# A linear-attention tail in another order: last inversion at once, merges among solves, projections later

## The chip, the cores and the metric

One Trainium2 chip, 8 cores. Each core computes one half (128 tokens) of one of four rows of the batch; the program is the same on all. The metric is the device time of the slowest core in us.

## The reference

A transformer-like block of six parts with residuals around them: a ternary-weight feed-forward, softmax attention, the ternary feed-forward again, a feed-forward with FP4 weights, gated linear attention (a delta rule in chunks), and an FP4 feed-forward at the end. The change is in the linear attention. For a head h and the tokens of a chunk it computes

```
A   = -(k_beta k^T * decay) * strict          # strictly lower triangular
Tm  = inverse(I - A)
u   = Tm v_beta ;  kcd = Tm (k_beta * exp(g))
v_new = u - kcd S ;  out = (q * exp(g)) S + (q k^T * decay) v_new
S'  = S * exp(g_last) + (k * exp(g_last - g))^T v_new
out = out * rsqrt(mean(out^2) + eps) * norm_w * silu(z) ;  x += out W_out^T
```

There are 32 value heads with 16 key heads, all of width 128.

## The kernel before

The linear attention goes in 16 **units** of one key head and its two value heads (h = 0, 1). A core's 256 tokens are two tiles of 128: OTHER (the half before) and OWN. So each unit has four 128x128 systems to invert and one state to hand from OTHER to OWN; no unit needs anything of another.

A unit runs through three classes. **Front** makes q, k, v, gate z, decays and the four systems. The **inversion**: the systems go to HBM, the 16x16 diagonal blocks of two units (a group, `Diagonals`) come back with one system's block in each of 64 partitions, GpSimd inverts them in four pieces (`invert(0..3)`, L1114 to L1125), they go to HBM and back (`store`, `load_inverses`), and GpSimd's `spread` (L1154) lays them out. **Middle** merges blocks to 32, 64 and 128 (levels 4, 5, 6): `merge_z` (TensorE, L1209 and L1213), `mask_z` (VectorE, L1272 and L1277), `merge_w` (TensorE, L1230, L1235, L1240), `keep_inv` (ScalarE, L1252, L1257, L1262). **Back** does, in this order, `solve_other` (L1296), `scale_vs`, `new_state` (L1303), `keep_state`, `read_state` (L1311), `right_side` and `scale_qs` (VectorE, L1398, L1407), `solve_own` (L1319), `scale_v`, `attend` (L1328), `out1` (L1418), `out_squares` (ScalarE, L1380), `variance` (L1423), `root` (GpSimd, L1439), `normal` (VectorE, L1431), `turn_out` (L1338), `keep_onT` (L1390) and `out_proj` (L1351), which adds to one bank over all 16 units.

A loop runs the classes of different units interleaved. Behind it each engine has a list of its own, written out by hand: `tensor_last`, `scalar_last`, `vector_last`, `gpsimd_last`, and the end of `transfers` for SP. Each engine takes its list strictly in order. From unit 12 on there are two **lanes** with buffers, banks and semaphores of their own: units 12 and 14 are in the first, 13 and 15 in the second. When the lists begin, units 11 to 15 have merges left, units 9 to 15 have parts of Back left, and the last group (units 14 and 15) is not inverted. Weights of `out_proj` come through two buffers by the unit's parity; units 12 and 13 borrow others. The load of `w_out` for unit u over 13 waits for `out_proj` of u - 4 (`op` at u - 3). When the last projection is done, VectorE adds it to x (L1933), and the last feed-forward follows.

## Time and profile before

| | us |
|---|---|
| median of 3 runs (lowest, highest) | 486.98 (486.46, 488.88) |
| the profiled execution | 484.19 |
| its span, slowest core (core 2) | 482.4 |
| spans of the 8 cores | 478.0 to 482.4 |
| TensorE busy | 372.0 (77%) |
| VectorE busy | 305.4 (63%) |
| ScalarE busy | 221.8 (46%) |
| GpSimd busy | 169.2 (35%) |

In the profile the engines are PE (TensorE's matmuls), PEld (its weight loads), DVE (VectorE), ACT (ScalarE), POOL (GpSimd) and SP. An arrow in brackets at the end of a row, with a time, is how long the engine was idle before that work and what it waited for. The names of tiles are those of the space they lie in: inverses and systems in arena, GpSimd's small systems in tern, roots and variances in softmax_space, the second lane's buffers in w_mix.

### The profile page before, as it was taken

How to read it: one execution, taken by the hardware profiler on the slowest of the kernel's cores; microseconds unless marked ns; L12 is line 12 of the kernel's file. 1: busy time of each engine (PE TensorE's matmuls, PEld its weight loads, DVE VectorE, ACT ScalarE, POOL GpSimd, SP SyncE). 2: the span in 40 equal slices, each digit the busy share in tenths (PEclk: the TensorE clock that was granted, in tenths of full speed). 3: DMA queues.
4: the chain of work that ended last, by engine and by line, in shares of the span. 5: the costliest groups of instructions: out<-in, count | busy, mean ns of one | idle time of the engine just before them, and what ended most of it. 6: DMA issues, size and time to landing. Idle time of an engine off the chain costs nothing. (4 is left out here: it accounts for less than half of the span.)

```text
span 482.4 us, 10805 instructions; the slowest of 8 cores (478.0 to 482.4 us)
## 1 busy us (share of the span) xinstructions
PE 372.0 (77%) x4126; PEld 291.7 (60%) x4126; DVE 305.4 (63%) x822; ACT 221.8 (46%) x577; POOL 169.2 (35%) x365
## 2 busy tenths in 40 slices
PE   0285896746674577886999999999999888876955
PEld 0174675534543456674778777887777677654734
DVE  1778899985935458875767778877778432222232
ACT  1530642743141434524566575666666464234323
POOL 3301205001331402483818446383664816030020
PEclk9997756697968588887998999999999785657676
DMA  7884000000000033435241523424321141020000
GB/s 217 264 176 141 0 0 2 2 0 0 1 0 1 1 84 105 115 117 117 92 96 45 137 94 104 123 83 92 122 46 32 45 102 40 0 44 26 0 1 12
DMA packets 47555, 32.32 MB, mean 67 GB/s; under 512 B 28176, under 2 KB 39952, under 8 KB 47504
## 3 DMA queue, kind: packets, MB, share of 16 engines
q1 hardware_dynamic: 46736, 29.07, 22.0%
q0 software_dynamic: 624, 2.23, 2.2%
q8 instruction: 33, 0.54, 0.5%
q10 hardware_dynamic: 144, 0.33, 0.3%
q14 instruction: 18, 0.15, 0.1%
HBM read 26.06 MB, written 5.57 MB: 66 GB/s over the span
## 5 line engine op out<-in xcount | busy, mean ns | idle before, releaser
L979 DVE SCALAR_TENSOR_TENSOR cod<-bank,taps,cod 128x128 f32<-128x128 f32 x192 | 74.1, 441 | 17.5 <-ACT cod L935 16.9
L862 PE MATMUL bank<-xnT,w_mix 128*128 128x256 f32 (+1 forms) x256 | 59.0, 382 | 3.5 <-DVE cod L979 3.5
L862 PEld LDWEIGHTS bank<-xnT,w_mix 128*128 128x128 f32 x256 | 46.9, 209 | 10.2 <-issue 4.2
L935 ACT ACTIVATE cod<-bank,taps 128x128 f32<-128x128 f32 (+1 forms) x64 | 24.9, 445 | 33.9 <-PE bank L862 26.2
L1123 POOL TENSOR_TENSOR tern<-tern,arena 64x14 f32<-64x14 f32 (+6 forms) x112 | 31.4, 280 | 8.8
L1120 POOL TENSOR_TENSOR arena<-tern 64x14 f32<-64x14 f32 (+6 forms) x112 | 30.2, 270 | 8.1
L1025 DVE SCALAR_TENSOR_TENSOR arena<-bank,softmax_space,act_s 128x128 f32<-128x128 f32 x64 | 18.0, 344 | 18.5 <-PE bank L926 18.5
L378 POOL TENSOR_SCALAR rstd<-mv 128x1 f32<-128x1 f32 x11 | 2.4, 220 | 76.5 <-DVE mv L354 76.5
L1439 POOL TENSOR_TENSOR softmax_space<-softmax_space,power 128x2 f32<-128x2 f32 x16 | 11.1, 694 | 49.9 <-DVE softmax_space L1423 33.4
L1277 DVE COPY arena<-bank 32x128 f32<-32x128 f32 (+1 forms) x48 | 16.1, 336 | 18.3 <-PE bank L1213 16.8
L1257 ACT ACTIVATE arena<-bank 32x128 f32<-32x128 f32 (+1 forms) x48 | 14.4, 300 | 28.0 <-PE bank L1235 20.7
L1042 POOL TENSOR_TENSOR softmax_space<-softmax_space,power 128x2 f32<-128x2 f32 x16 | 11.2, 703 | 44.4 <-DVE softmax_space L996 44.4
L1252 ACT ACTIVATE arena<-bank 32x256 f32<-32x256 f32 x64 | 23.9, 373 | 6.4 <-PE bank L1230 5.2
L389 PE MATMUL bank<-consts,xn 128*128 128x128 f32 x22 | 5.3, 381 | 26.4 <-DVE xn L364 26.4
L1213 PE MATMUL bank<-arena 32*32 32x32 f32 (+1 forms) x384 | 20.3, 217 | 4.3 <-ACT arena L1252 3.1
L1213 PEld LDWEIGHTS bank<-arena 32*32 32x32 f32 (+1 forms) x384 | 16.2, 128 | 12.3 <-ACT arena L1252 7.6
L1037 POOL TENSOR_TENSOR hid<-softmax_space 128x384 f32<-128x384 f32 x16 | 15.3, 953 | 21.8 <-DVE softmax_space L987 21.2
L537 PE MATMUL bank<-xh,tern 128*128 128x256 f16 x64 | 18.1, 316 | 4.9 <-DVE tern L2106 3.8
L1235 PE MATMUL bank<-arena 32*32 32x32 f32 (+1 forms) x384 | 20.6, 219 | 1.4 <-DVE arena L1277 1.3
L1235 PEld LDWEIGHTS bank<-arena 32*32 32x32 f32 (+1 forms) x384 | 16.4, 129 | 8.0 <-issue 3.9
L475 POOL TENSOR_TENSOR cod<-arena,half 128x2048 bf16<-128x2048 f32 x2 | 7.3, 3642 | 36.7 <-issue 36.7
L389 PEld LDWEIGHTS bank<-consts,xn 128*128 128x128 f32 x22 | 3.3, 188 | 27.9 <-DVE xn L364 16.8
(247 smaller groups left out, 1013.0 us busy)
## 6 DMA issues: line engine op xcount, KB each, us to landing
w_mix<-in_w_mix SPq DMA_DIRECT2D x16, 512.0 KB, 3.6
w_z<-in_w_z SPq DMA_DIRECT2D x16, 256.0 KB, 2.7
systems<-arena SPq DMA_DIRECT2D x16, 256.0 KB, 3.5
w_out<-in_w_out SPq DMA_DIRECT2D x14, 256.0 KB, 3.9
arena<-in_w_up SPq DMA_DIRECT2D x1, 1024.0 KB, 9.7
arena<-in_w_gate SPq DMA_DIRECT2D x1, 1024.0 KB, 12.4
arena<-in_w_down SPq DMA_DIRECT2D x1, 1024.0 KB, 14.8
arena<-in_up POOLq DMA_DIRECT2D x1, 1024.0 KB, 14.4
```

What stands on the lines that cost most here:

```text
L537: mm = pe.matmul(ps[:, j * W:(j + 1) * W], w[:, k, e * P:(e + 1) * P], part[:, k, columns(n)], start=(k == 0 and part is xh), stop=(k == D ...
L862: mm = pe.matmul(bank[pair][:, j * T + first:(j + 1) * T], w_mix[u % 2][:, k, c * P:(c + 1) * P], xnT[:, k, first:T], start=(k == 0), stop ...
L935: act.activation(cv[:, dst], bank[c // 2][:, src], ACT.Copy, scale=taps[:, u, c, TAPS - 1:TAPS]).then_inc(s["tap"], 1)
L979: dve.scalar_tensor_tensor(cv[:, dst], bank[c // 2][:, src], taps[:, u, c, TAPS - 1 - shift:TAPS - shift], cv[:, dst], ALU.mult, ALU.add). ...
L1025: dve.scalar_tensor_tensor(sysT[r][:, q, :], bank[2][:, t * 256:t * 256 + P], factor[r][:, GCN, t, h:h + 1], dec[:, q, :], ALU.mult, ALU.m ...
L1037: pool.tensor_tensor(sq[:, :], kq[self.r][:, :], kq[self.r][:, :], ALU.mult).then_inc(s["sq"], 1)
L1120: finished(pool.tensor_tensor(step, a[:, j * SMALL + j + 1:(j + 1) * SMALL].unsqueeze(2).to_broadcast(shape), xi[:, j, 0:j].unsqueeze(1).t ...
L1123: finished(pool.tensor_tensor(xi[:, j + 1:, 0:j], xi[:, j + 1:, 0:j], step, ALU.add))
L1213: mm = pe.matmul(bank[self.z_bank][odd, at], system[even, odd], self.inv[even, g, 1, h, even], start=True, stop=True)
L1235: mm = pe.matmul(bank[self.w_bank][even, q * w:(q + 1) * w], z[odd, q, :], invT[odd, odd], start=True, stop=True)
L1252: act.activation(self.inv[rows, :, :, :, rows].rearrange("p g k h c -> p (g k h) c"), bank[self.w_bank][rows, 0:8 * 2 * w].rearrange("p (n ...
L1277: dve.tensor_copy(zm[self.lane][level][odd, :, :], z[odd, :, :]).then_inc(self.s["zm"], 1)
```

## The change

Only the lists behind the loop change; no instruction is added to an engine or taken from it, except for two waits.

- GpSimd runs `invert(0..3)` of the last group at once, with root(10) and root(11) behind it, then the spread, then the other roots.
- TensorE's merges of units 14 and 15 stand among the solves of 12 and 13, with the ScalarE and VectorE work that goes with them; before, they stood behind attend(12) with only turn_out(12) and out_proj(12) among them.
- `out_proj` of 11, 12 and 13 moves behind read_state(15); those of 9 and 10 move back a little too.
- SP loads `w_out` of unit 11 behind the store and load of the inverses.
- `turn_out` waits for the unit's bank to be read, and `normal` for the on buffer to be turned, which the order implied before.

The diff, with the list of ScalarE left out (it follows TensorE's new order: keep_inv of 14 and 15 among scale_vs, keep_state and scale_v of 12 and 13; keep_onT(12) behind scale_v(15)):

```diff
--- before.py
+++ after.py
@@ -1334,6 +1334,8 @@
                     pe.wait_ge(self.s["on"], 2 * self.k + 2)
 
                     pe.wait_ge(s["nv"], 2 * min(u + LAST_LAG - SYSTEM_LAG, NK))
+                    if u > NK - LAST_LAG:
+                        pe.wait_ge(self.s["onT"], self.k)
                     for h in range(2):
                         mm = pe.transpose(bank[self.turn][:, h * P:(h + 1) * P], on[self.lane][:, h, :], ident)
                     mm.then_inc(self.s["oturn"], 1)
@@ -1426,6 +1428,8 @@
                 def normal(self, dve):
                     u, r = self.u, self.r
                     dve.wait_ge(self.s["rms"], self.k + 1)
+                    if u > NK - LAST_LAG:
+                        dve.wait_ge(self.s["oturn"], self.k)
                     dve.wait_ge(s["zg"], u + 1)
                     for h in range(2):
                         dve.scalar_tensor_tensor(on[self.lane][:, h, :], osb[self.lane][:, h, :], rms[self.lane][:, h:h + 1],
@@ -1625,12 +1629,12 @@
                 last = Diagonals(NK // GROUP - 1)
                 Front(NK - 1).store_systems(sp)
                 last.load(sp)
-                for u in (10, 12, 13, 11):
+                for u in (10, 12, 13):
                     load("w_out", u)
                 last.store(sp)
                 last.load_inverses(sp)
-                load("w_out", 14)
-                load("w_out", 15)
+                for u in (11, 14, 15):
+                    load("w_out", u)
 
             front = {NK - 1: Front(NK - 1)}
             middle = {u: Middle(u) for u in range(NK - 5, NK)}
@@ -1639,118 +1643,114 @@
             def tensor_last(pe):
                 middle[11].merge_z(pe, 5)
                 middle[13].merge_z(pe, 4)
-                back[10].solve_own(pe)
                 middle[11].merge_w(pe, 5)
                 middle[13].merge_w(pe, 4)
+                middle[11].merge_z(pe, 6)
+                back[10].solve_own(pe)
+                middle[11].merge_w(pe, 6)
+                middle[13].merge_z(pe, 5)
                 back[10].attend(pe)
-                back[9].turn_out(pe)
-                middle[11].merge_z(pe, 6)
-                middle[13].merge_z(pe, 5)
-                back[9].out_proj(pe)
-                middle[11].merge_w(pe, 6)
                 middle[12].merge_z(pe, 4)
                 middle[13].merge_w(pe, 5)
+                back[11].solve_other(pe)
+                middle[12].merge_w(pe, 4)
+                back[11].new_state(pe)
+                back[9].turn_out(pe)
                 middle[13].merge_z(pe, 6)
-                middle[12].merge_w(pe, 4)
-                back[11].solve_other(pe)
+                back[11].read_state(pe)
                 middle[13].merge_w(pe, 6)
-                back[11].new_state(pe)
-                back[10].turn_out(pe)
                 middle[12].merge_z(pe, 5)
-                back[11].read_state(pe)
+                back[9].out_proj(pe)
+                back[11].solve_own(pe)
                 back[13].solve_other(pe)
                 middle[12].merge_w(pe, 5)
+                back[11].attend(pe)
+                back[10].turn_out(pe)
                 back[13].new_state(pe)
-                back[10].out_proj(pe)
-                back[11].solve_own(pe)
                 middle[12].merge_z(pe, 6)
                 back[13].read_state(pe)
-                back[11].attend(pe)
                 middle[12].merge_w(pe, 6)
+                back[10].out_proj(pe)
+                back[12].solve_other(pe)
                 back[13].solve_own(pe)
-                back[12].solve_other(pe)
-                back[13].attend(pe)
+                middle[14].merge_z(pe, 4)
                 back[12].new_state(pe)
-                back[11].turn_out(pe)
-                back[12].read_state(pe)
-                back[13].turn_out(pe)
-                back[11].out_proj(pe)
-                back[12].solve_own(pe)
-                back[13].out_proj(pe)
-                back[12].attend(pe)
-
-                middle[14].merge_z(pe, 4)
                 middle[15].merge_z(pe, 4)
                 middle[14].merge_w(pe, 4)
                 middle[15].merge_w(pe, 4)
-                back[12].turn_out(pe)
+                back[12].read_state(pe)
+                back[13].attend(pe)
                 middle[14].merge_z(pe, 5)
-                back[12].out_proj(pe)
+                back[11].turn_out(pe)
                 middle[15].merge_z(pe, 5)
                 middle[14].merge_w(pe, 5)
+                back[12].solve_own(pe)
                 middle[15].merge_w(pe, 5)
                 middle[14].merge_z(pe, 6)
+                back[12].attend(pe)
                 middle[15].merge_z(pe, 6)
                 middle[14].merge_w(pe, 6)
+                back[13].turn_out(pe)
                 middle[15].merge_w(pe, 6)
-
                 back[14].solve_other(pe)
                 back[15].solve_other(pe)
                 back[14].new_state(pe)
                 back[15].new_state(pe)
                 back[14].read_state(pe)
                 back[15].read_state(pe)
+                back[11].out_proj(pe)
                 back[14].solve_own(pe)
                 back[15].solve_own(pe)
+                back[12].turn_out(pe)
                 back[14].attend(pe)
                 back[15].attend(pe)
+                back[12].out_proj(pe)
+                back[13].out_proj(pe)
                 back[14].turn_out(pe)
                 back[15].turn_out(pe)
                 back[14].out_proj(pe)
                 back[15].out_proj(pe)
 
...
@@ -1758,43 +1758,41 @@
 
             def vector_last(dve):
                 front[15].systems(dve)
+                middle[11].mask_z(dve, 5)
+                back[10].right_side(dve)
+                middle[13].mask_z(dve, 4)
                 back[9].normal(dve)
-                back[10].right_side(dve)
                 back[10].scale_qs(dve)
-                middle[11].mask_z(dve, 5)
-                middle[13].mask_z(dve, 4)
-                back[10].out1(dve)
-                back[10].variance(dve)
                 middle[11].mask_z(dve, 6)
                 middle[13].mask_z(dve, 5)
+                back[10].out1(dve)
                 middle[12].mask_z(dve, 4)
+                back[10].variance(dve)
                 middle[13].mask_z(dve, 6)
-                back[10].normal(dve)
-                middle[12].mask_z(dve, 5)
                 back[11].right_side(dve)
                 back[11].scale_qs(dve)
+                middle[12].mask_z(dve, 5)
+                back[10].normal(dve)
+                back[11].out1(dve)
+                middle[12].mask_z(dve, 6)
+                back[11].variance(dve)
                 back[13].right_side(dve)
                 back[13].scale_qs(dve)
-                middle[12].mask_z(dve, 6)
-                back[11].out1(dve)
-                back[11].variance(dve)
-                back[13].out1(dve)
-                back[13].variance(dve)
                 back[11].normal(dve)
-                back[12].right_side(dve)
-                back[12].scale_qs(dve)
-                back[13].normal(dve)
-                back[12].out1(dve)
-                back[12].variance(dve)
-
                 middle[14].mask_z(dve, 4)
                 middle[15].mask_z(dve, 4)
+                back[12].right_side(dve)
+                back[13].out1(dve)
+                middle[14].mask_z(dve, 5)
+                back[12].scale_qs(dve)
+                middle[15].mask_z(dve, 5)
+                back[13].variance(dve)
+                back[13].normal(dve)
+                middle[14].mask_z(dve, 6)
+                back[12].out1(dve)
+                middle[15].mask_z(dve, 6)
+                back[12].variance(dve)
                 back[12].normal(dve)
-                middle[14].mask_z(dve, 5)
-                middle[15].mask_z(dve, 5)
-                middle[14].mask_z(dve, 6)
-                middle[15].mask_z(dve, 6)
-
                 back[14].right_side(dve)
                 back[14].scale_qs(dve)
                 back[15].right_side(dve)
@@ -1808,14 +1806,14 @@
 
             def gpsimd_last(pool):
                 last = Diagonals(NK // GROUP - 1)
-                back[10].root(pool)
                 last.invert(pool, 0)
                 last.invert(pool, 1)
                 last.invert(pool, 2)
+                last.invert(pool, 3)
+                back[10].root(pool)
                 back[11].root(pool)
-                last.invert(pool, 3)
+                last.spread(pool)
                 back[13].root(pool)
-                last.spread(pool)
                 back[12].root(pool)
                 back[14].root(pool)
                 back[15].root(pool)
```

## Rows read from the trace of the kernel before

**Rows 1.** The head of the page.

```profile
span 482.4 us, 10805 instructions; the slowest of 8 cores (478.0 to 482.4 us)
```

**Rows 2.** Windows, core 2: length; busy of PE, PEld, DVE, ACT, POOL; clock; DMA share, GB/s.

```profile
392.93:465.94 73.01, 58.68 (x804) 46.07 (x804) 18.08 (x60) 28.23 (x94) 13.79 (x37) 0.67 0.11 29
392.93:400.90 7.97, 6.97 (x238) 5.71 (x238) 3.11 (x11) 4.42 (x16) 1.91 (x4) 0.95 0.52 135
400.90:410.20 9.30, 8.32 (x108) 6.69 (x109) 1.72 (x5) 4.04 (x12) 5.33 (x21) 0.50 0.05 17
410.20:413.90 3.70, 2.09 (x33) 1.70 (x32) 0.94 (x3) 1.71 (x6) 0.00 (x0) 0.96 0.00 0
413.90:434.10 20.20, 17.02 (x62) 13.27 (x61) 4.58 (x15) 5.04 (x20) 4.41 (x10) 0.50 0.13 26
434.10:441.50 7.40, 4.46 (x218) 3.56 (x217) 1.92 (x8) 3.68 (x13) 0.69 (x1) 0.96 0.13 40
441.50:454.40 12.90, 11.20 (x113) 8.99 (x114) 1.68 (x5) 5.14 (x16) 0.00 (x0) 0.50 0.00 1
454.40:461.80 7.40, 4.75 (x25) 3.52 (x25) 3.52 (x12) 3.24 (x13) 1.32 (x2) 0.96 0.00 0
461.80:465.94 4.14, 3.88 (x12) 2.63 (x12) 0.61 (x2) 0.95 (x2) 0.13 (x1) 0.62 0.01 2
```

**Rows 3.** TensorE's waits, core 2, 392.93 to 465.94: total, times, longest.

```profile
PE bank L1338 <- DVE on L1431: 3.2, 2, 2.2
PE bank L1213 <- ACT arena L1252: 1.9, 3, 0.7
...
PE bank L1351 <- ACT onT L1390: 1.7, 1, 1.7
```

**Rows 4.** The same waits on core 4.

```profile
core 4 of [0, 1, 2, 3, 4, 5, 6, 7], span 481.1 us
...
PE bank L1209 <- POOL arena L1154: 4.3, 2, 2.9
```

**Rows 5.** Timeline of GpSimd, core 2: start, length, work, and idle time before.

```profile
398.83 0.70 POOL L1439 TENSOR_TENSOR softmax_space<-softmax_space,power 128x2 f32<-128x2 f32 x1 [7.53 <-DVE softmax_space L1423]
399.50 0.84 POOL L1114 TENSOR_TENSOR tern<-tern,arena 64x256 f32<-64x256 f32 x1
...
407.53 0.26 POOL L1123 TENSOR_TENSOR tern<-tern,arena 64x44 f32<-64x44 f32 x1
424.34 0.69 POOL L1439 TENSOR_TENSOR softmax_space<-softmax_space,power 128x2 f32<-128x2 f32 x1 [16.55 <-issue]
...
426.89 0.61 POOL L1125 COPY tern<-tern 64x256 f32<-64x256 f32 x1
...
432.90 1.04 POOL L1154 TENSOR_TENSOR arena<-arena,consts 128x512 f32<-128x512 f32 x1 [4.73 <-DMA arena<-inverses]
```

**Rows 6.** DMA issues from 380 on: KB each, median us to landing.

```profile
w_out<-in_w_out SPq DMA_DIRECT2D x4, 256.0 KB, 3.2
...
tern<-systems SPq DMA_DIRECT2D x1, 64.0 KB, 4.6
```

**Rows 7.** Timeline of all engines: the issue of the diagonals' load.

```profile
393.65 0.60 SPq L1093 DMA_DIRECT2D tern<-systems  x1
```

**Rows 8.** Timeline of TensorE: a merge_z(6) and a projection at either clock.

```profile
396.13 0.68 PE L1213 MATMUL bank<-arena 64*64 64x64 f32 x8
...
397.89 1.13 PE L1351 MATMUL bank<-w_out,onT 128*128 128x256 f32 x4
...
415.76 1.11 PE L1213 MATMUL bank<-arena 64*64 64x64 f32 x8
...
431.21 1.91 PE L1351 MATMUL bank<-w_out,onT 128*128 128x256 f32 x4
```

**Rows 9.** Timeline of all engines: turn_out(14), and the end of the stretch.

```profile
461.70 0.69 PE L1338 MATMUL bank<-consts,on 128*128 128x128 f32 x2 [2.18 <-DVE on L1431]
...
465.96 0.43 DVE L1933 TENSOR_TENSOR x<-bank,x 128x256 f32<-128x256 f32 x1 [3.39 <-PE bank L1351]
```

34 lines of the change are left out of this document (17 added, 17 removed).

## The prediction

> **What bounds the kernel now.** I read first the page's head, for the span of the core that sets the time [rows 1], then the stretch which the change touches in windows on that core [rows 2], then TensorE's waits in it [rows 3], the same waits on another core [rows 4], GpSimd's timeline [rows 5], the transfers [rows 6] and the issue of one of them [rows 7], and single TensorE groups at either clock [rows 8]. The end of the stretch is in [rows 9].
>
> The change touches only what stands behind the loop over units. On core 2 that stretch runs from 392.93, where TensorE begins the first instruction of tensor_last, to 465.96, where VectorE adds the result to x [rows 2, 9]: 73.0 of 482.4 us. TensorE is busy 58.68 of them and idle 14.33; VectorE is busy 18.08, ScalarE 28.23, GpSimd 13.79 [rows 2]. So the stretch is TensorE's queue, run in order, plus its stalls. The reader is to see two more things in [rows 2]. The granted clock alternates: 0.95 or more in four stretches, together 26.5 us with 18.27 us of TensorE work (6.97, 2.09, 4.46, 4.75), and 0.50 in nearly all the rest; 1.00 is 2.4 GHz and 0.50 is 1.2 GHz. And the stalls are spread: 3.2 us in 413.9 to 434.1, 2.9 in 434.1 to 441.5, 1.7 in 441.5 to 454.4, 2.65 in 454.4 to 461.8. They are waits for copies, normal and onT of the same unit [rows 3]: the queue has nothing of another unit to put there, above all when the merges of 14 and 15 run alone.
>
> On core 4 TensorE also waits 4.3 us for the spread (L1154) [rows 4]. [rows 5] says why: the last GpSimd piece of the inversion stands behind root(11), which came at 424.34 after GpSimd had been free from 407.79 (407.53 + 0.26). On core 2 the spread ended at 433.94 and the queue reached merge_z(14, 4) only then too, so it cost nothing there.
>
> **The change, part by part.** I work against the profiled execution (484.19 us, 1.8 more than its span); the median of the runs shown is 2.8 us above it, and I take the same difference in us off that median.
>
> *No work is removed or added.* Every TensorE, ScalarE, VectorE and GpSimd instruction of the stretch stays, and every DMA. What can change is TensorE's 14.33 us of idle time and the clock at which its 58.68 us run.
>
> *Inversion in one go.* The diagonals' load is issued at 393.65 and takes 4.6 us to land [rows 6, 7]; root(10), then the inversion, started at 398.83 and 399.50 [rows 5], so I let it start between 397.5 and 399.5, at 398.3. Pieces 0 to 2 took 8.29 us (399.50 to 407.79) and piece 3 with its copy 2.49 (425.01 to 427.50); 10.8 in all, so it ends at 409.1. From that copy's end to the spread's start, through the store and the load back, went 5.4 us (427.50 to 432.90): ready at 414.5. The spread now also stands behind root(11), which needs attend(11), out1 and the squares.
>
> *Root(10) behind the inversion.* It had run at 398.83; now it ends at 409.1 + 0.7 = 409.8, and normal(10) at 410.4. Behind normal(10) on VectorE wait out1(11) and mask_z(12, 6); behind turn_out(10) on TensorE waits everything. When is TensorE there? Before, the same TensorE work with turn_out(10), but without solve_own(11) and attend(11), had ended at 411.3. Less turn_out, with 2.1 us for those two at the low clock (1.06 each in the timeline) and some 1 us fewer stalls, it is 411.8. So at the low clock, which held from 400.9 to 410.2 [rows 2], nothing waits (1.4 us to spare). If the clock were full from 401, TensorE would be there at 407.7 and stall 2.8 us. Zero and 2.8 are the bounds of this edit.
>
> *Is the spread in time?* Ahead of merge_z(14, 4) stand another 9.5 us at the low clock (turn_out(10), new_state(13), merge_z(12, 6), read_state(13), merge_w(12, 6), out_proj(10), solve_other(12), solve_own(13)): 421.3. Root(11) can run at about 415.1, the spread ends at 416.8. In time by 4.5 us; at full clock by about 1. So the 4.3 us wait of [rows 4] goes too, on cores where it is.
>
> *Merges of 14 and 15 among the solves of 12 and 13.* This is where the stalls go. I walked the four queues instruction by instruction with the durations of the timeline. At the low clock I find about 1.2 us of stalls up to 401 (VectorE's masks and ScalarE's four copies of a level of 4), and none after, up to the last turn_outs: each merge's copies lie under a solve. At full clock TensorE's groups take about 0.6 of the time, and the copies do not shrink; stalls return, at turn_out(10) up to 2.8, and at the masks that stand behind normal(13) and out1(12) about 1 each. Where a stall goes, the next thing late is TensorE's own queue. I take 4 us of idle time left, between 1.2 and 10.
>
> *Projections of 11, 12, 13 put off.* Before, TensorE waited 2.18 us at turn_out(14) for normal(14) [rows 9]. Projections 12 and 13 now lie there: 2 x 1.13 at full clock, 2 x 1.91 at the low one [rows 8]. At full clock they are hidden; at the low one they reach 1.6 us past the wait, which is no loss against doing them earlier, as it is the same work.
>
> *Transfers.* The w_out load of unit 11 is moved behind the store and the load of the inverses on SP's queue: issued by 412, landed some 3.2 us later [rows 6], and used after 440: free. The load of unit 15's weights waits until out_proj(11) is done, which is now late: out_proj(11) to out_proj(15) is 11 us of the queue at the low clock and about 8 at full clock, against 3.2 us: free, with 4 us or more to spare.
>
> *The sum.* 14.3 - 4 = 10.3 us less, if TensorE's busy time stays 58.7, that is if the granted clock keeps its share (0.67 [rows 2]).
>
> *The clock.* If it fell at 400.9 as before and stayed at 0.50, the 11.3 us of work that ran in the three later full-clock stretches would take 1.65 times as long (1.11 to 0.68, 1.91 to 1.13 [rows 8]): 7.4 us more. With 1.2 us of idle time the gain is 14.3 - 1.2 - 7.4 = 5.7 us. If it were full from 410 on, 30.8 us of low-clock work (17.02, 11.20 and some 2.6 of the last) would take 18.7, 12.1 less, with stalls up to 10: 14.3 + 12.1 - 10 = 16.4 us less. The clock follows no simple measure of busy time here: 0.50 for 20.2 us with TensorE 84% busy (17.02), and 0.96 for 7.4 us with TensorE 60% busy (4.46) behind it [rows 2]. So I keep the share of before.
>
> The Trainium skill (TensorE: Matmul & The Clock Gate, Part 1) says that the low clock is the default and that sustained activity releases it. By that rule the closer queue would be granted more, and the sum would be the 16.4. The 20 us stretch at 0.50 and 84% busy speaks against it, the fall behind the stretch with stalls at 434 to 441 for it.
>
> **The rivals.**
> 1. *Forecast:* stalls go, clock share as before: -10.3 us, and -7.5 to -13 with the stalls between 1.2 and 7. Chance 0.46.
> 2. *The clock stays low* behind 400.9, since the merges' 32-column matmuls are now spread over the whole stretch: -5.7, with some stalls -3.5 to -7.5. For it: of the 65 us behind 400.9, three stretches with 42.4 us (9.30, 20.20, 12.90) ran at 0.50 [rows 2]. Chance 0.24.
> 3. *The clock is full* from about 410: -13 to -18, by the sum -16.4. For it: in each of the first four stretches at 0.95 or more TensorE was idle for 13% to 44% before the clock fell [rows 2], and most of that idle time goes. Chance 0.14.
> 4. *The change does not do what it says:* the merges of 14 and 15 still start late, as the spread comes late (var(11) behind VectorE's queue). It would need to be over 4.5 us later than I have it, and to give up the whole gain it would have to come at 431. Stalls then take back what they gave: within 2.4 us. Against it: attend(11) stands ahead of everything of unit 12's solve. Chance 0.10.
> 5. *Slower:* root(10) waits for the inversion and the inversion for the diagonals. TensorE stands at turn_out(10), VectorE at normal(10), nothing of another unit can pass. The price is what the inversion ends later than 410.5; from 10.3 us later on, i.e. with the diagonals landing later than about 410 instead of 398, it is slower than before (+2.4 at 412). They would have to take over 16 us instead of 4.6 [rows 6]. Chance 0.06.
>
> **The numbers.** 0.5% is 2.4 us, about what a measurement tells from no change. Forecast: 486.98 - 10 = 477.0 us. Rivals 1 and 2 give 473.5 to 483.5, rival 3 reaches down to 469. The range 471 to 483.5 leaves out the deep end of rival 3, 4 and 5: about 0.2. The likeliest case alone is 474 to 479.5. Faster by over 0.5%: 0.46 + 0.24 + 0.14 = 0.84; within 0.5%: 0.10; slower: 0.06.
>
> **What the profile after would show.** GpSimd: L1114 to L1125 without a gap, some 10.8 us, ending near 409; then L1439, and L1154 near 416. TensorE: the first L1209 of units 14 and 15 near 421 instead of 435.4, with no wait for L1154 on any core; idle time of the stretch some 4 us instead of 14.3; L1351 three times between 445 and 456. VectorE's L1933 at about 455.7 instead of 465.96, and the 16.4 us behind it as before. Rival 2 is a granted clock under 0.58 in the stretch, rival 3 one over 0.8. The prediction is wrong if TensorE waits long at L1338 near 410, if idle time above 8 us is left, or if the last chain from attend(15) to x grows.

## The result, and the profile after

The changed kernel takes 465.97 us, the median of 4 runs (463.78 to 469.55), where the kernel before took 486.77 (486.46 to 488.88): a ratio of 0.9552 with a 95% interval of 0.9511 to 0.9593, or 20.8 us less. (The 486.98 of the table ahead is the median of three of the four runs of before.) Runs in which the cores of one die had a lower clock and took longer than the others, such as that of 469.55, count in the medians but not in the ratios. The forecast was 477.0 us, with 471 to 483.5 as its range. The direction was right; the gain is twice what was forecast, and the time lies below the range. The profiled execution took 463.78 us.

The busy time and the clock in 40 slices, from the page of the profile before and then from that of after, with its head as in [rows 1]:

```profile
PE 372.0 (77%) x4126; PEld 291.7 (60%) x4126; DVE 305.4 (63%) x822; ACT 221.8 (46%) x577; POOL 169.2 (35%) x365
...
PEclk9997756697968588887998999999999785657676
```

```profile
span 462.0 us, 10805 instructions; the slowest of 8 cores (456.1 to 462.0 us)
...
PE 358.5 (78%) x4126; PEld 282.6 (61%) x4126; DVE 304.3 (66%) x822; ACT 220.8 (48%) x577; POOL 167.0 (36%) x365
...
PEclk9997755598887768988777899999999999779996
```

The stretch from the first merge_z(11, 5) to the addition to x, on the core on which the prediction was worked out; the first row answers to the first of [rows 2], and the second is what is left of the span behind it:

```profile
390.49:441.78 51.29, 47.69 (x804) 38.16 (x804) 19.70 (x64) 27.47 (x94) 13.63 (x37) 0.83 0.17 41
441.78:457.70 15.92, 6.77 (x50) 5.06 (x50) 5.14 (x15) 4.12 (x11) 1.52 (x3) 0.73 0.03 9
```

The same stretch on core 0, the slowest now, with windows of 10 us (busy of PE, PEld, DVE, ACT, POOL, then clock, DMA share, GB/s):

```profile
core 0: us, PE busy (x) PEld busy (x) DVE busy (x) ACT busy (x) POOL busy (x), PEclk, DMA share, GB/s
395.19:445.98 50.79, 44.60 (x804) 35.90 (x804) 19.39 (x64) 27.14 (x94) 14.85 (x38) 0.90 0.20 46
395.19:400.00 4.81, 2.34 (x138) 2.06 (x139) 2.33 (x8) 0.90 (x4) 1.04 (x1) 0.88 0.45 84
400.00:410.00 10.00, 10.00 (x177) 8.36 (x176) 1.90 (x6) 5.36 (x19) 6.04 (x21) 0.54 0.28 82
410.00:420.00 10.00, 10.00 (x117) 8.11 (x120) 5.03 (x16) 5.75 (x21) 5.01 (x12) 1.00 0.28 52
420.00:430.00 10.00, 7.68 (x298) 6.21 (x295) 3.58 (x13) 6.91 (x24) 0.69 (x1) 1.00 0.12 30
430.00:440.00 10.00, 9.72 (x70) 7.73 (x70) 4.20 (x15) 5.75 (x20) 0.69 (x1) 1.00 0.09 24
440.00:445.98 5.98, 4.85 (x24) 3.44 (x23) 2.34 (x9) 2.47 (x11) 1.38 (x2) 1.00 0.02 7
446.00:462.00 16.00, 6.78 (x50) 5.12 (x50) 5.12 (x15) 4.12 (x11) 1.52 (x3) 0.73 0.03 9
```

The reader is to see two things. On core 2 the stretch is 21.7 us shorter than in [rows 2] (51.29 for 73.01): TensorE's idle time went from 14.33 to 3.60, and its busy time from 58.68 to 47.69 for the same 804 matmuls. And the clock alternates much less: on core 0 there is one stretch at the low level, up to about 410, and 1.00 from there to the addition to x. On core 2 it is the same (17.1 us at 0.50, then 30.4 us at 1.00). Not every core is so: on cores 1, 3 and 5 the low level comes back for 3.4 us near 422 to 427, and on core 6 for 17 us. The rows are of core 2, of the head of the stretch on core 1, and of core 6:

```profile
394.30:411.40 17.10, 17.10 (x232) 13.84 (x231) 4.08 (x14) 7.85 (x27) 9.19 (x31) 0.50 0.28 61
411.40:441.78 30.38, 27.59 (x428) 21.66 (x426) 12.95 (x42) 17.84 (x63) 4.45 (x6) 1.00 0.08 22
```

```profile
391.50:411.70 20.20, 20.20 (x356) 16.60 (x351) 5.58 (x18) 8.89 (x29) 9.21 (x31) 0.50 0.30 64
```

```profile
415.60:432.70 17.10, 16.66 (x192) 13.53 (x193) 5.46 (x17) 8.90 (x30) 1.38 (x2) 0.50 0.01 2
```

Over the eight cores, the means of this stretch in the two profiled executions (each core's own windows, added up and divided by eight) are:

| | length | TensorE busy | idle | clock | from x's addition to the end |
|---|---|---|---|---|---|
| before | 73.08 | 57.41 | 15.67 | 0.70 | 16.5 |
| after | 52.61 | 47.82 | 4.79 | 0.83 | 16.0 |

So the stretch gave 20.5 us: 10.9 of idle time and 9.6 of busy time. That is nearly the whole gain of the kernel.

TensorE's waits of core 0 from 395.19 to 446, where [rows 3, 4] show those of before on cores 2 and 4 (total, times, longest):

```profile
PE bank L1209 <- POOL arena L1154: 2.3, 1, 2.3
PE bank L1230 <- issue: 2.2, 1, 2.2
PE bank L1340 <- DVE on L1435: 0.8, 1, 0.8
PE bank L1213 <- ACT arena L1252: 0.6, 1, 0.6
```

The first of them is merge_z(13, 4) at 397.95, which waits for the spread of the group of systems before; the last group's spread is waited for on no core. GpSimd's timeline on core 0, for [rows 5] (start, length, work, idle time before):

```profile
402.34 0.84 POOL L1114 TENSOR_TENSOR tern<-tern,arena 64x256 f32<-64x256 f32 x1 [4.45 <-DMA tern<-systems]
...
412.52 0.60 POOL L1125 COPY tern<-tern 64x256 f32<-64x256 f32 x1
413.09 0.70 POOL L1443 TENSOR_TENSOR softmax_space<-softmax_space,power 128x2 f32<-128x2 f32 x1
417.21 0.69 POOL L1443 TENSOR_TENSOR softmax_space<-softmax_space,power 128x2 f32<-128x2 f32 x1 [3.42 <-DVE softmax_space L1425]
418.61 1.18 POOL L1154 TENSOR_TENSOR arena<-arena,consts 128x512 f32<-128x512 f32 x1 [0.72 <-DMA arena<-inverses]
```

And from the timeline of core 0, TensorE's merges of level 4 of units 14 and 15, turn_out(14), and the addition to x, for [rows 9]:

```profile
419.88 0.44 PE L1209 MATMUL bank<-arena 32*32 32x16 f32 x32
...
424.29 0.61 PE L1230 MATMUL bank<-arena 32*32 32x32 f32 x47 [2.18 <-issue]
...
442.94 0.44 PE L1340 MATMUL bank<-consts,on 128*128 128x128 f32 x2 [0.79 <-DVE on L1435]
...
445.98 0.42 DVE L1931 TENSOR_TENSOR x<-bank,x 128x256 f32<-128x256 f32 x1 [2.36 <-PE bank L1353]
```

The inversion is one piece of 10.8 us (402.34 to 413.12), the spread ends at 419.79 and TensorE takes it at 419.88. The one stall of more than 0.8 us behind 400 is 2.18 us of "issue" (TensorE waited for nothing that the records show) inside merge_w(4) of units 14 and 15. It is 1.2 to 2.3 us on the eight cores, and on cores 1, 3, 5 and 6 the low level begins in it or within 0.8 us behind it.

### The profile page after: what moved, and what is told of

The parts are those of the page before. It is cut to its first block, busy times and chain, and to the rows that moved or that the text cites. A ratio compares the mean times of both kernels' runs of the same rounds, so it can differ in the third digit from the quotient of the medians.

```text
span 462.0 us, 10805 instructions; the slowest of 8 cores (456.1 to 462.0 us)
## 1 busy us (share of the span) xinstructions
PE 358.5 (78%) x4126; PEld 282.6 (61%) x4126; DVE 304.3 (66%) x822; ACT 220.8 (48%) x577; POOL 167.0 (36%) x365
## 4 chain that ended last, share of the span: by engine, by line
POOL 21%; issue 17%; PE 12%; DMA 11%; DVE 9%; ACT 4%; POOLq 0%; ACTq 0%; SPq 0%; DVEq 0%
POOL tern L1123 6%; POOL arena L1120 6%; DMA inverses<-tern 4%; DMA arena<-inverses 4%; PE bank L862 3%; POOL hid L1037 2%; DVE cod L979 2%; DMA systems<-arena 2%; PE bank L537 2%; DMA tern<-systems 2%; PE bank L550 2%; POOL arena L1154 1%; DVE hh L601 1%; POOL softmax_space L1443 1%; POOL tern L1114 1%
## 5 line engine op out<-in xcount | busy, mean ns | idle before, releaser
L862 PE MATMUL bank<-xnT,w_mix 128*128 128x256 f32 (+1 forms) x256 | 60.3, 388 | 3.5 <-DVE cod L979 3.5
L862 PEld LDWEIGHTS bank<-xnT,w_mix 128*128 128x128 f32 x256 | 48.1, 215 | 10.3 <-issue 4.2
L1257 ACT ACTIVATE arena<-bank 32x128 f32<-32x128 f32 (+1 forms) x48 | 14.3, 299 | 16.6 <-PE bank L1235 12.4
L1213 PEld LDWEIGHTS bank<-arena 32*32 32x32 f32 (+1 forms) x384 | 14.4, 119 | 9.2 <-ACT arena L1252 5.1
L1213 PE MATMUL bank<-arena 32*32 32x32 f32 (+1 forms) x384 | 18.5, 208 | 1.9 <-ACT arena L1252 1.6
L1154 POOL TENSOR_TENSOR arena<-arena,consts 128x512 f32<-128x512 f32 x8 | 8.5, 1057 | 30.8 <-DMA arena<-inverses 30.8
L960 ACT ACTIVATE softmax_space<-bank,softmax_space 128x256 f32<-128x256 f32 x32 | 13.4, 471 | 11.8 <-PE bank L906 6.3
L1235 PE MATMUL bank<-arena 32*32 32x32 f32 (+1 forms) x384 | 18.6, 208 | 0.1
```

The costliest lines, as they stand in the source:

```text
L862: mm = pe.matmul(bank[pair][:, j * T + first:(j + 1) * T], w_mix[u % 2][:, k, c * P:(c + 1) * P], xnT[:, k, first:T], start=(k == 0), stop ...
L1213: mm = pe.matmul(bank[self.z_bank][odd, at], system[even, odd], self.inv[even, g, 1, h, even], start=True, stop=True)
L1235: mm = pe.matmul(bank[self.w_bank][even, q * w:(q + 1) * w], z[odd, q, :], invT[odd, odd], start=True, stop=True)
```

## The experiments

Two theories stand against each other: that only stalls went and the clock does not hang on them (the forecast, and theory B of the expectations), and that fewer stalls also keep TensorE at 2.4 GHz (theory A). In the runs with fills the output of the added matmuls is read by nobody, so the work is the kernel's and some more. Ratios are to the kernel before on the same chip (487.95 us with e1 to e4, 489.01 with e5 to e8, 485.51 with e9 to e12). Lengths, idle times and clocks are means over the eight cores of one profiled execution, as in the table above. The table has, from all the runs that the ratios count, the mean of the eight cores' spans (lowest to highest run) and the mean granted clock of the whole span. The kernel's time is that of the slowest core and scatters more than this mean.

| kernel (runs) | mean span of the cores, us | clock |
|---|---|---|
| before (35) | 477.9 to 483.1 | 0.836 |
| e1 (10) | 479.1 to 480.9 | 0.839 |
| e11 (8) | 481.2 to 484.6 | 0.841 |
| e3 (7) | 476.6 to 478.2 | 0.848 |
| e7 (4) | 466.5 to 468.7 | 0.849 |
| e2 (4) | 466.9 to 468.3 | 0.846 |
| e12 (4) | 462.2 to 463.9 | 0.855 |
| e8 (4) | 459.5 to 462.7 | 0.851 |
| e4 (4) | 460.1 to 461.9 | 0.858 |
| the change (3) | 459.8 to 460.1 | 0.860 |
| e5 (3) | 455.1 to 460.5 | 0.863 |
| e9 (4) | 457.1 to 458.9 | 0.863 |
| e6 (3) | 453.3 to 455.4 | 0.882 |
| e10 (4) | 452.2 to 456.2 | 0.882 |

**e1: GpSimd's and SP's new order alone, in the kernel before.**

```diff
                 last.invert(pool, 2)
-                back[11].root(pool)
                 last.invert(pool, 3)
-                back[13].root(pool)
+                back[10].root(pool)
+                back[11].root(pool)
                 last.spread(pool)
+                back[13].root(pool)
```

(root(10) is taken from ahead of the inversion, and w_out's load of unit 11 goes behind that of the inverses.)

> The kernel before with only the lists of GpSimd and SP changed (inversion in one go, roots behind it; w_out of unit 11 behind the inverses). If the interleaving of the merges is what pays, this gives little: the wait for the spread goes (0 on core 2, 1.2 to 4.3 us on the other cores), but normal(10) stands early on VectorE's old list and root(10) now comes near 410 instead of 399, so that TensorE stalls 3 to 7 us near 403 to 410: within -2 to +4 us of before. Rival: if the late spread was the main cost, it is 4 us or more faster.

486.2 us, ratio 0.9982 [0.9948, 1.0017]: the same as before. The stretch is 74.9 us, with 15.8 idle at a clock of 0.68. The wait for the last spread (up to 3.2 us before) is gone on all cores, but the idle time is not less; the 3 to 7 us of stall that were expected near turn_out(10) came as 0.2 to 1.2 us, on six cores. The early inversion is worth nothing while TensorE's queue does not come for it.

**e2: the merges of 14 and 15 back in one block behind the solves of 12 and 13, all else as after** (ScalarE's keep_inv and VectorE's mask_z moved with them).

```diff
-                middle[14].merge_z(pe, 4)
                 back[12].new_state(pe)
...
                 back[13].turn_out(pe)
+                middle[14].merge_z(pe, 4)
                 middle[15].merge_z(pe, 4)
```

> The changed kernel, but the merges of 14 and 15, their masks and copies stand in one block behind turn_out(13), as before. Theory A (stalls in the block also make the clock fall): idle time of the stretch rises from 4.8 to some 9 us, the granted clock falls behind the block for about 13 us on all cores, as it did before at 441: 8 to 11 us slower than the changed kernel. Theory B (the clock does not hang on the stalls of the block): only the idle time comes back, 4 to 5 us slower, clock of the stretch stays near 0.83.

473.46 us, ratio 0.9729 [0.9682, 0.9776]: 1.8% of the time of before, or 8.6 us, are lost against the change. Idle time is 9.3 (4.5 more), busy 50.7 (2.9 more), clock 0.75, and the stretch is 60.0 us long: of the 20.5 us that the change took from it, 7.4 come back. The other 13 stay, so they came of the rest of the change (the order of units 11 to 13 and of the other engines' lists, and the early inversion). Windows of two cores over the block of merges:

```profile
core 0: us, PE busy (x) PEld busy (x) DVE busy (x) ACT busy (x) POOL busy (x), PEclk, DMA share, GB/s
425.00:435.00 10.00, 6.06 (x228) 5.48 (x229) 2.61 (x10) 4.79 (x15) 0.69 (x1) 0.50 0.01 3
...
core 4: us, PE busy (x) PEld busy (x) DVE busy (x) ACT busy (x) POOL busy (x), PEclk, DMA share, GB/s
425.00:435.00 10.00, 7.74 (x196) 6.95 (x185) 2.01 (x6) 5.36 (x16) 0.00 (x0) 0.50 0.01 3
```

The block brings back both: TensorE idle for 3.9 and 2.3 of 10 us on these two cores (1.0 to 4.7 over the eight), and the low clock, on six cores 0.50 and on two 0.64 and 0.68. But on four cores the low level does not begin behind the block's own stalls. Core 0 up to the block's first matmul, and from it on:

```profile
418.00:423.84 5.84, 3.89 (x23) 2.70 (x21) 2.40 (x8) 2.13 (x9) 0.69 (x1) 1.00 0.10 37
423.84:434.00 10.16, 6.10 (x281) 5.42 (x281) 2.39 (x10) 5.76 (x19) 0.69 (x1) 0.50 0.02 5
```

What lies ahead of 423.84 is the chain of solves of 12 and 13, which has no merges in it any more: four stalls of 0.27, 0.47, 0.70 and 0.75 us behind 417. The block's first own stall, 1.80 us, ends at 426.69. It is the same on cores 1, 2 and 4; on the others the level falls in that first stall or behind it. The merges among the solves thus fill the stalls of both.

**e3: the kernel before, with seven matmuls of 256 columns in the stalls of its block of merges.**

```diff
+            def fill(pe, n):
+                for i in range(n):
+                    pe.matmul(bank[0][:, 256:512], ident, consts[:, 0:256], start=True, stop=True)
...
                 middle[15].merge_z(pe, 4)
+                fill(pe, 2)
                 middle[14].merge_w(pe, 4)
...
                 back[12].turn_out(pe)
+                fill(pe, 1)
                 middle[14].merge_z(pe, 5)
+                fill(pe, 3)
                 back[12].out_proj(pe)
...
                 middle[14].merge_w(pe, 5)
+                fill(pe, 1)
                 middle[15].merge_w(pe, 5)
```

> The kernel before with seven idle matmuls added (128x128 by 128x256 in f32, 0.52 us each at full clock) where TensorE stalls in the merges of 14 and 15; their output is read by nobody. It is more work and removes no wait. Theory A (clock falls behind stalls): the clock stays at 1.00 behind 441, the 12.9 us that follow at 0.50 shrink by some 4 us, and the kernel is 2 to 4 us faster than before in spite of 3.7 us more work. Theory B (the clock does not hang on these stalls): the clock is 0.50 behind 441 all the same and the kernel is 0 to 2 us slower.

483.8 us, ratio 0.9932 [0.9901, 0.9964]: more work, and 3.3 us less time. Over the eight cores the stretch is 71.3 us (73.1 before), idle time 12.8 (15.7), the clock 0.76 (0.70). The windows of 440 to 450, of cores 0 and 4 of the kernel before, and of the same cores of this one:

```profile
core 0: us, PE busy (x) PEld busy (x) DVE busy (x) ACT busy (x) POOL busy (x), PEclk, DMA share, GB/s
440.00:450.00 10.00, 8.26 (x105) 6.91 (x106) 1.88 (x6) 3.53 (x11) 0.00 (x0) 0.50 0.01 2
...
440.00:450.00 10.00, 7.61 (x114) 5.83 (x114) 2.01 (x6) 4.68 (x15) 0.00 (x0) 0.50 0.02 3
```

```profile
440.00:450.00 10.00, 9.13 (x125) 6.64 (x123) 2.89 (x10) 4.29 (x14) 0.00 (x0) 1.00 0.01 2
...
440.00:450.00 10.00, 9.14 (x123) 6.62 (x122) 1.43 (x4) 5.07 (x16) 0.00 (x0) 1.00 0.01 2
```

Before, the clock in this window is 0.50 on seven cores and 0.55 on the eighth. With the fills it is 1.00 on five, 0.97, 0.84 and 0.83 on the others. No instruction of the kernel was moved and none waits less for its data: only the activity in the stalls is new. This is the clock shown apart from the stalls, for the low stretch behind the block of merges. The other one, 413.9 to 434.1 in [rows 2], was not filled in any run and stays (on core 3 from 413 to 433).

**e4: projections of 11 and 13 early again, in the changed kernel.**

```diff
                 middle[14].merge_w(pe, 5)
+                back[11].out_proj(pe)
                 back[12].solve_own(pe)
...
                 middle[15].merge_w(pe, 6)
+                back[13].out_proj(pe)
                 back[14].solve_other(pe)
```

(Both are taken from their late places; projection 12 stays late.)

> The changed kernel, but the output projections of 11 and 13 are not put off: that of 11 stands behind merge_w(14, 5), that of 13 behind merge_w(15, 6). By my walk they are the same work at another place: at full clock about 1 us of TensorE work moves ahead of the last chain and is no longer under it, so 0 to 2 us slower. If putting them off is a large part of the gain, it is 3 us or more slower.

465.65 us, ratio 0.9558 [0.9506, 0.961]: no difference that the measurement could tell (it resolves some 2.5 us). The profiled execution shows a small one: idle time 6.0 for 4.8, as the last wait, at turn_out(14), is 1.4 us on every core for 0.8. Putting off these two projections is free, and worth 1 us or so at most. Putting off the third was not tried alone.

**e5: the changed kernel with six matmuls in the stalls around the head of the stretch.**

```diff
+                if i == NK:
+                    fill(pe, 2)
...
             def tensor_last(pe):
+                fill(pe, 1)
                 middle[11].merge_z(pe, 5)
+                fill(pe, 3)
                 middle[13].merge_z(pe, 4)
```

> The changed kernel with six idle matmuls of 128x128 by 128x256 added where TensorE stalls at the end of the loop and the begin of the lists (two ahead of new_state(10), one ahead of merge_z(11, 5), three ahead of merge_z(13, 4)); nobody reads their output. Theory A (the clock falls behind stalls): the 0.50 stretch of about 10 us that follows these stalls gets shorter or goes, busy time of the stretch falls by up to 4 us in spite of 3 us more work: 1 to 4 us faster. Theory B: the clock falls there all the same, 0 to 2 us slower. The stall of 1 us ahead of the loop's last merge_z(5) stays, so some falls may stay.

The stretch is 49.1 us (52.6 after), at a clock of 0.94 (0.83), on core 0 without any fall:

```profile
388.36:435.82 47.46, 42.46 (x810) 33.52 (x810) 19.36 (x63) 27.03 (x94) 14.78 (x38) 1.00 0.18 45
```

The time, 467.69 us and a ratio of 0.9578 [0.9481, 0.9674], does not show it; 1 to 4 us had been expected. The low stretch at the head is gone on four cores (0, 1, 3, 7) and there for 3.4 to 14 us on the others, where it was 10 to 24 us in the change. The mechanism is seen in the rows, its worth in the kernel's time is not (the mean spans of the three runs, 455.1 to 460.5, do not settle it either); the cores reach the stretch at times several us apart, and the slowest core sets the time.

**e6: e5, and nine more matmuls in the feed-forward at the end.**

```diff
+        def ff_fill(pe, n, count):
+            if n == len(KINDS) - 1:
+                for i in range(count):
+                    pe.matmul(bank[2][:, 256:512], ident, consts[:, 0:256], start=True, stop=True)
...
                 pe.wait_ge(s_c, 16)
+            ff_fill(pe, n, 4)
...
                 if e2 == 0:
+                    ff_fill(pe, n, 1)
...
             up(1)
+            ff_fill(pe, n, 4)
```

> As the fill at the head, and nine more idle matmuls in the last feed-forward (four while TensorE waits for its norm, one ahead of its first matmul, four while it waits for the first hidden pair). Theory A: the clock of the last 16 us stays near 1.00 instead of about 0.7, and from the add to x to the end it takes 13.5 to 15 us instead of 15.9. Theory B: 16 to 19 us there, as the idle matmuls run at the low clock and are in the way.

460.04 us, ratio 0.9429 [0.9362, 0.9497]: the fastest kernel of the study, its interval clear of the change's 0.9552 [0.9511, 0.9593]. The stretch is 50.3 us (52.6 in the change). The part behind the stretch fell from 16.0 to 14.3 us, on all eight cores; its row on core 0, for the last of after:

```profile
442.23:456.50 14.27, 8.54 (x68) 6.22 (x66) 5.15 (x15) 4.12 (x11) 1.53 (x3) 0.98 0.03 9
```

These two parts make some 4 of the 6 us by which the ratio is below that of the change; the rest is not accounted for.

**e7: the roots and the inversion in GpSimd's old order, all else as after.**

```diff
+                back[10].root(pool)
                 last.invert(pool, 0)
                 last.invert(pool, 1)
                 last.invert(pool, 2)
-                last.invert(pool, 3)
-                back[10].root(pool)
                 back[11].root(pool)
+                last.invert(pool, 3)
                 last.spread(pool)
```

> The changed kernel with GpSimd's list nearly as before (root(10) ahead, root(11) ahead of the last piece of the inversion, and the spread behind that). Root(11) comes near 415, the inversion ends near 418, and store and load take 5.4 us more: the spread ends near 425, and merge_z(14, 4), reached near 420, waits 4 to 6 us. If the interleaving needs the early inversion, it is 4 to 9 us slower than the changed kernel (with a fall of the clock behind the wait at the upper end). If the inversion's place does not matter, 0 to 1 us.

473.82 us, ratio 0.9731 [0.9656, 0.9805]: some 8 us of the gain are gone. From TensorE's waits on core 0:

```profile
PE bank L1209 <- POOL arena L1154: 8.7, 2, 7.0
```

The longest of these, 6.9 to 7.7 us on every core, is the wait of merge_z(14, 4) for the last spread. Idle time is 10.4 us. So the early merges need the early inversion, and e1 shows that the inversion needs them.

**e8: merge_w(15, 4) moved behind attend(13)**, to break up the run of 128 small matmuls in which the 2.18 us of "issue" stand.

```diff
                 middle[14].merge_w(pe, 4)
-                middle[15].merge_w(pe, 4)
                 back[12].read_state(pe)
                 back[13].attend(pe)
+                middle[15].merge_w(pe, 4)
                 middle[14].merge_z(pe, 5)
```

> The changed kernel with read_state(12) and attend(13) put between merge_w(14, 4) and merge_w(15, 4). In the trace TensorE has a gap of 1.2 to 2.3 us within these 128 small matmuls that no wait explains. If it is the issue of so many small instructions in a row, the gap shrinks below 0.7 us and the kernel is 0.5 to 2 us faster; if it is something tied to the place in the program, the gap stays and the time is within 1 us.

466.92 us, ratio 0.9574 [0.9515, 0.9634]: no change. The issue gap went from 1.2 to 2.3 us on every core to 0.6 at most, and idle time from 4.8 to 4.1 us, but the clock fell to 0.75: waits for the copies of level 4 came in its place, and the low level began behind them on all eight cores between 423 and 428.5. TensorE's timeline on core 0:

```profile
425.47 0.34 PE L1213 MATMUL bank<-arena 32*32 32x32 f32 x10 [1.08 <-ACT arena L1252]
...
427.56 0.97 PE L1213 MATMUL bank<-arena 64*64 64x64 f32 x8 [0.47 <-ACT arena L1262]
```

**e9: e8 with three matmuls in those new stalls.**

```diff
                 back[11].turn_out(pe)
+                fillm(pe, 2, 7)
                 middle[15].merge_z(pe, 5)
...
                 middle[15].merge_w(pe, 5)
+                fillm(pe, 1, 1)
                 middle[14].merge_z(pe, 6)
```

> The kernel with read_state(12) and attend(13) between the two merge_w of level 4, and three idle matmuls where it then stalled: two ahead of merge_z(15, 5), one ahead of merge_z(14, 6). There the clock fell on all eight cores although the gap of 2 us was gone and the idle time was less. Theory A (it falls behind TensorE's stalls): with these stalls filled the clock stays at 1.00 from 415 to 445, the stretch's clock rises from 0.75 to 0.85 or more, 2 to 4 us faster than without the fill. Theory C (it falls behind a run of small matmuls, whatever the stalls): it falls at 424 to 428 all the same, and the time is the same or 1 us more.

463.22 us, ratio 0.9544 [0.9522, 0.9566]. Against e8 (0.9574 [0.9515, 0.9634]) that is not a difference in the kernel's time, where 2 to 4 us had been expected; but the mean spans of the cores are lower in every run (457.1 to 458.9, against 459.5 to 462.7), and the clock is higher. The stretch is 51.2 us (55.3 in e8), the clock 0.85, part of it from a shorter low stretch at the head, which the fills do not touch. Core 1, from 423 to 433, in e8 and in e9:

```profile
423.00:433.00 10.00, 9.67 (x75) 7.77 (x75) 2.80 (x9) 5.78 (x21) 1.38 (x2) 0.51 0.01 2
```

```profile
423.00:433.00 10.00, 9.91 (x94) 7.71 (x94) 4.80 (x16) 6.18 (x22) 1.38 (x2) 1.00 0.01 2
```

TensorE is over 96% busy in both rows and does a quarter more matmuls in the second. All eight cores are at 1.00 there, and from 415 to the addition to x. Theory C, that the run of small matmuls makes the clock fall, is out for this place.

**e10: e9 with the fills of e6** (no other edit).

> All idle matmuls together (end of the loop, begin of the lists, the three of the split order, last feed-forward), on the changed kernel with the split order. Theory A: 457 to 460 us, 0 to 3 us under the kernel with the fills at head and end, at 460.0. Theory C: 461 to 465 us, as the fall of the split order comes in.

462.41 us (457.68 to 464.48), ratio 0.9511 [0.9452, 0.957]. The stretch is 49.3 us, on five cores at 1.00 throughout; core 0:

```profile
395.43:443.43 48.00, 43.76 (x817) 34.64 (x818) 19.49 (x63) 27.02 (x94) 14.77 (x38) 1.00 0.19 45
```

The part behind it is 14.2 us, as in e6. In the time of the slowest core it is not measurably faster than e6, nor than the change, and the 457 to 460 us of theory A were missed. The fall near 424 to 428 by which theory C reached 461 to 465 is on no core: all eight are at 1.00 from 420 to 430. In the mean span of the cores all four runs (452.2 to 456.2) are below the change's three (459.8 to 460.1). The slowest core of the profiled execution began the stretch at 399.2, 4 to 12 us behind the others, and had 1.00 in all of it.

**e11: the control for e3: the same seven matmuls in the kernel before, where TensorE does not wait.**

```diff
                 back[11].out_proj(pe)
+                fill(pe, 7)
                 back[12].solve_own(pe)
```

> A control: the kernel before with the same seven idle matmuls, but all in one place, ahead of solve_own(12), where TensorE has hardly a stall behind it (on the other cores the wait for the spread follows a little later). If it is more work as such that holds the clock, it helps as much as the fill of the stalls (3 us faster than before). If only filled stalls do, the clock still falls to 0.50 behind the merges of 14 and 15, and the time is 0 to 5 us more than before, less what the work covers of the wait for the spread.

489.43 us, ratio 1.0062 [1.0033, 1.0091]: 3 us slower. Stalls and clock are as before (14.9 us idle, 0.69). What helped in e3 was not that there were more matmuls but where they stood. That they would not have helped close to the block but outside its stalls was not tried.

**e12: root(10) ahead of the inversion in the changed kernel.**

```diff
+                back[10].root(pool)
                 last.invert(pool, 0)
...
                 last.invert(pool, 3)
-                back[10].root(pool)
                 back[11].root(pool)
```

> The changed kernel with root(10) ahead of the inversion, as before, and all else as changed. I priced root(10) behind the inversion at 0 to 2.8 us; no wait at turn_out(10) is in the trace, so I expect no difference: within 1 us, or up to 1 us slower as the inversion starts later where root(10) waits for var(10). If root(10)'s place is dear, it is 2 us or more faster.

468.73 us, ratio 0.9649 [0.9607, 0.9691]: about 1% slower than the change, where no difference had been expected. The first of these two rows is from GpSimd's timeline on core 4, the second from TensorE's waits there:

```profile
402.55 0.70 POOL L1443 TENSOR_TENSOR softmax_space<-softmax_space,power 128x2 f32<-128x2 f32 x1 [8.46 <-DVE softmax_space L1425]
```

```profile
PE bank L1209 <- POOL arena L1154: 7.7, 2, 5.8
```

In VectorE's new list variance(10) comes late, and the inversion stood behind its root until 403.22. The last spread is then waited for, 0.4 to 5.8 us, on every core. That the change puts the roots behind the inversion is worth 3 to 5 us (2.8 by the medians, 4.7 by the ratios, 3.1 by the mean spans); the prediction had it at a cost between nothing and 2.8.

## Why the prediction was wrong

**What held.**

*Idle time.* "I take 4 us of idle time left": 3.60 on core 2, and 4.8 as a mean over the cores. This is the term of 10.3 us, and it came out at 10.7 on that core (14.33 less 3.60).

*The inversion in one go, and the spread in time.* 10.8 us as forecast. On core 2, which began 2.4 us earlier than before, the spread ended at 415.57 for a use at 416.62; on core 0, where the diagonals' load was issued only at 397.77, there was nothing to spare (419.79 for 419.88). No core waits, which is as forecast; the margin of 4.5 us was not there, since TensorE was faster than its low-clock times. At full clock the forecast had about 1, and 1.0 us is what is seen on seven cores: there root(11), which waits for attend(11), sets the spread's time and not the inversion. e7 prices the edit at about 8 us with the spread's wait in it.

*Root(10).* No core waits at turn_out(10). That was the cost taken. The other bound, 2.8 us at a full clock, is borne out by a run with fills: in e6 core 5 is at 1.00 up to there and waits 2.29 us.

```profile
408.23 0.44 PE L1348 MATMUL bank<-consts,on 128*128 128x128 f32 x2 [2.29 <-DVE on L1443]
```

That the order brings something was missed (e12).

*Projections and transfers.* Free, by e4 for two of the three projections; the waits show none for a weight. The wait at turn_out(14) went from 2.18 to 0.8 us.

*The rest.* A mean of 16.0 us behind the addition to x, 16.4 forecast.

**The step that failed** is the last sentence of the part on the clock: "So I keep the share of before." The share was 0.67 on core 2 and 0.70 over the cores; it became 0.83. In 430 to 440 seven cores of the changed kernel are at 1.00 and one at 0.87; in 440 to 450 before, none was over 0.55. The sum took the busy time as fixed at 58.7 us, and it fell to 47.7, which is nearly the whole of the miss: 11 us on that core, 9.6 over the cores.

That this is the clock can be worked out from the cores of the kernel before, which do the same work at different shares of it: core 6 was busy 61.66 us at 0.64, core 7 49.60 us at 0.82. That is 67 us for a clock of one, so 0.13 more clock is 8.7 us. The 0.9 left are not explained by it, and it can be more: core 2 after was busy 1.9 us less than core 7 before at nearly the same clock, and core 6 after 3.0 less than core 0 before, both at 0.75. Ends of matmuls that are modelled, and that lie free where a stall follows, could be the cause, which is not shown.

The rival with the full clock had been given 0.14, and its sum was right in its mechanism but mis-sized in one term: 14.3 + 12.1 less up to 10 us of stalls made 16.4. The stalls were taken at their bound, as a full clock was thought to uncover the copies. They were 3.60 on core 2, with the clock full from 411.4 on, and 14.3 + 12.1 - 3.6 is 22.8, against 21.7 measured there. So the range was also too short on the side of this rival.

**Why the clock rose.** The reason for keeping the share was that 84% busy at 0.50 for 20.2 us and 60% busy at 0.96 for 7.4 us lay side by side in [rows 2]. Both were read as "busy time does not matter". Read in order of time they say something else: the low stretch comes behind the idle one. Fills in the stalls keep the clock up (e3, e5, e9), the same fills elsewhere do not (e11), and with the merges taken out of the solves into a block the stalls and the low clock come back (e2). For the longest low stretch of before, 413.9 to 434.1, it is argued and not shown: on core 2 it comes behind new_state(13), which waited 1.6 us for scale_vs (in 410.2 to 413.9 of [rows 2]; the row of the waits of before is below); after the change that wait is gone and so is the low stretch, e2 brings neither back, and no run filled it. By the ratio 1.65 it is worth 6.7 of its 17.0 us of busy time, more than the 4.4 of the stretch from 441.5.

```profile
PE bank L1303 <- ACT w_mix L1359: 1.6, 1, 1.6
```

The Trainium skill (TensorE: Matmul & The Clock Gate, Part 1) says that the low clock is the default and activity releases it, and in "A second HAM failure mode" that many short pauses between groups of matmuls make the clock swing; the experiments agree, with 1.00 for 0.50 on five cores in e3. How soon activity releases it is another matter: on core 1 of the changed kernel TensorE was busy for 20.2 us on end at 0.50.

The two causes can't be added up as if they were apart. Of the 20.5 us, 10.9 are idle time and 9.6 busy time, but the second came, in part by experiment and in part by argument, of the first. What stays open is the size of the effect for a given stall. Among the cores of the kernel before, more idle time does not go with a lower clock: core 7 had the highest clock (0.82) with 16.7 us idle, core 6 the lowest (0.64) with 14.8. e8 had less idle time than the change (4.1 against 4.8 us) and a lower clock (0.75 against 0.83), and the change's core 0 kept 1.00 through 2.3 us of idle time in 420 to 430. Where the idle time lies and how it is parted decides, and these runs don't say by what rule. The first of the low stretches, from about 400 on core 0 (0.54 in 400 to 410 with TensorE 100% busy), is left after the change, and so are stalls ahead of it, 0.61 and 2.32 us there; e5 removed it on four cores, with fills in those stalls.

## What to carry to other kernels

Where the clock alternates in the windows, read them in order of time and look at the stalls ahead of each low stretch first. A gain in stalls can then be worth more than itself, since the work behind them runs faster too: here 10.9 us of stalls went with 20.5 us, but in e8 0.7 us less of stalls came with a stretch 2.7 us longer. Price both cases, with the stalls of each. Where a stall can't be removed, matmuls whose output nobody reads, placed in it, are a cheap test of this, and here a gain (0.9932 in the kernel before; in the changed one 14.3 for 16.0 us in the last part). An order of GpSimd and an order of TensorE that need each other (e1, e7) are to be changed together and judged together.

## What the runs showed of the hardware

- The low clock began behind short stalls. In e8 the longest of those behind 415 were 1.08 and 0.47 us on core 0, and 1.07 and 0.43 on core 1, where the low level held for 10 us behind them with TensorE 97% busy. A stall of 2.18 us by itself did not bring it on core 0 of the changed kernel.
- More work made the kernel faster: seven matmuls of 256 columns in stalls were busy for 4.0 us on seven cores (4.9 on core 2) and gave 3.3 us less in the whole (e3). The same seven outside stalls cost 3 us (e11).
- A run of 128 matmuls of 32 x 32 showed 1.2 to 2.3 us in which TensorE waited for nothing in the records, on all eight cores. With larger matmuls between its halves it was 0.6 us or less (e8).
